# Moving work off GpSimd and out of the row layout in a four-layer graph kernel

**Trace summary.** The page is one execution under the profiler, slowest core; times in us unless marked ns, Lnnn a source line. Parts: engine busy times, 40 slices in busy tenths (PEclk is TensorE's granted clock), DMA queues, the critical chain, the costliest instruction groups (busy, mean ns, idle before and its releaser), DMA issues.

```text
span 842.3 us, 6609 instructions
## 1 busy us (share of the span) xinstructions
PE 518.8 (62%) x1860; PEld 305.1 (36%) x1860; DVE 539.5 (64%) x1513; ACT 302.0 (36%) x357; POOL 515.6 (61%) x513
## 2 busy tenths in 40 slices
PE   1236475699977999979797466334335433653142
PEld 1212134244435565534245455223224322442131
DVE  2098946519899654989133774638957587566653
ACT  0259462156940341497644031012222122131221
POOL 6999549986677231766300646757767677677630
PEclk8568555599997999999798658566666656666555
DMA  8977840189966111499501131112212212122100
GB/s 348 406 220 322 360 178 1 67 331 401 376 277 214 52 67 40 164 410 394 200 14 38 55 88 48 47 40 55 53 47 47 54 48 55 42 53 56 44 18 6
DMA packets 35035, 120.72 MB, mean 143 GB/s; under 512 B 9014, under 2 KB 21748, under 8 KB 25972
## 3 DMA queue, kind: packets, MB, share of 16 engines
q1 hardware_dynamic: 20258, 80.99, 24.9%
q0 software_dynamic: 9888, 38.44, 14.3%
q10 hardware_dynamic: 4846, 0.80, 0.7%
HBM read 114.66 MB, written 5.55 MB: 143 GB/s over the span
## 4 chain that ended last, share of the span: by engine, by line
PE 23%; DVE 20%; POOL 20%; DMA 13%; issue 10%; another core or an unknown queue 8%; ACT 5%; SPq 0%; POOLq 0%; ACTq 0%
PE ps L115 22%; POOL X L926 15%; DMA ring<-in_adjT_dram 9%; DMA rows<-in_adj_dram 4%; DVE agg L1810 4%; DVE I L1515 3%; DVE G L1807 2%; DVE V L1525 2%; ACT G L1142 2%; POOL G L916 2%; DVE G L1801 1%; DVE st L1734 1%; POOL look L948 1%; DVE t L1752 1%
## 5 line engine op out<-in xcount | busy, mean ns | idle before, releaser
L916 POOL DMA_INDIRECT G<-near,IX x176 | 172.9, 983 | 64.0 <-issue 50.8
L926 POOL TENSOR_TENSOR X<-X,ring 128x2708 f32<-128x2708 f32 (+1 forms) x22 | 130.0, 5911 | 25.9 <-DMA ring<-in_adjT_dram 23.0
L115 PE MATMUL ps<-ring,xT_s 128*128 128x512 f32 (+2 forms) x264 | 115.0, 579 | 10.0 <-DMA ring<-in_adjT_dram 10.0
L115 PE MATMUL ps<-ring,hwu 128*128 128x512 f32 (+3 forms) x264 | 117.2, 598 | 1.0 <-ACT hwu L1023 1.0
L115 PE MATMUL ps<-ident,agg 128*128 128x128 f32 (+1 forms) x44 | 15.8, 456 | 145.9 <-DVE agg L1810 106.4
L1515 DVE FIND_INDEX8 I<-V,rows 128x8 uint32<-128x340 f32 (+2 forms) x176 | 88.1, 504 | 0.0
L1525 DVE MAX8 V<-rows 128x8 f32<-128x340 f32 (+2 forms) x176 | 85.5, 496 | 0.8
L1807 DVE TENSOR_TENSOR G<-G,T 128x1152 f32<-128x1152 f32 (+1 forms) x22 | 29.8, 1356 | 75.0 <-ACT G L1142 68.2
L115 PEld LDWEIGHTS ps<-ring,hwu 128*128 128x128 f32 (+1 forms) x264 | 52.2, 208 | 66.0 <-issue 64.7
L1030 ACT ACTIVATE binT<-ring 128x2708 bf16<-128x2708 f32 (+1 forms) x22 | 54.0, 2455 | 41.9 <-PE ps L115 35.9
L115 PEld LDWEIGHTS ps<-ring,xT_s 128*128 128x128 f32 (+1 forms) x264 | 47.3, 200 | 58.7 <-issue 46.0
(11 more groups left out here) (239 smaller groups left out, 1003.5 us busy)
## 6 DMA issues: line engine op xcount, KB each, us to landing
ring<-in_adjT_dram SPq DMA_DIRECT2D x48, 1354.0 KB, 12.6
rows<-in_adj_dram POOLq DMA_DIRECT2D x17, 1354.0 KB, 8.2
rows<-in_adj_dram SPq DMA_DIRECT2D x4, 1354.0 KB, 10.5
G<-near,IX POOLq DMA_INDIRECT x176
xT_s<-in_xT_dram SPq DMA_DIRECT2D x1, 1354.0 KB, 6.3
near<-hwu SPq DMA_DIRECT2D x1, 1344.0 KB
out_dram<-yo SPq DMA_DIRECT2D x21, 64.0 KB
near2f<-hwu SPq DMA_DIRECT2D x5, 256.0 KB
```

The lines of the kernel that those rows point to most:

```text
L115: return pe.matmul(dst, lhsT, rhs, start=start, stop=stop, skip_group_check=True)
L916: pool.indirect_dma_start(out=dst, out_offset=None, in_=table, in_offset=bass.IndirectOffsetOnAxis(ap=index, axis=0), engine_sem=o_g).then ...
L926: pool.tensor_tensor(S[0:rn(j), 0:N], S[0:rn(j), 0:N], ring[0:rn(j), j % RING, :], ALU.add).then_inc(o_S, 1)
```

**Starting point.**

| what | value |
|---|---|
| profiled execution | 843.99 us, span 842.3 us, mean granted clock 0.734 |
| PE, DVE, ACT, POOL busy | 518.8, 539.5, 302.0, 515.6 us |
| chain that ended last | PE 23%, DVE 20%, POOL 20%, DMA 13%, issue 10% |
| of it POOL X L926 | 15% |
| POOL adding `S` (L926) | 22 instructions, 5911 ns each, 130.0 us busy |
| ring loads by SyncE's queue | 1354 KB each, 12.6 us from issue to landing (median) |
| moved, in slices of 21 us from the start | 348 406 220 322 360 178 1 67 331 401 376 277 214 52 GB/s |

**Computes.**

```python
def L0(h, adj, W, a):                     # D = 128, N = 2708
    hw = h @ W
    pos, neg = (adj > 0), (adj < 0)       # as float
    h_plus, h_minus = pos @ hw, neg @ hw
    a1, a2 = a[:128], a[128:]
    e_plus  = leaky_relu(h_plus @ a1 + h_minus @ a2, 0.2)
    e_minus = leaky_relu(h_minus @ a1 + h_plus @ a2, 0.2)
    scores = where(adj > 0, e_plus[None, :], -9e15)
    scores = where(adj < 0, e_minus[None, :], scores)
    return (softmax(scores, axis=1) * adj) @ hw

def L1(H, A, W, b):
    A_t = A + eye(N)
    D_inv = A_t.sum(axis=1) ** -0.5
    return relu((D_inv[:, None] * A_t * D_inv[None, :]) @ (H @ W.T + b))

x = layernorm(x + L0(x, adj, W0, a0))
x = layernorm(x + L1(x, adj, W1, b1))
x = layernorm(x + L2(x, adj, W2, a2))     # attention with 4 heads over the neighbours
x = layernorm(x + L3(x, adj, ...))        # gelu messages summed over the neighbours, update, layernorm
```

**Change tried.** The sums `S` on GpSimd are gone; the row sums of layer 1 are the sum of the 64 candidates that VectorE keeps of each row, and the diagonal. They come in two parts, blocks below `AHEAD` (now 15) and the rest, which ScalarE scales into `hw1` ahead of its block 14 of layer 1 (`scaled_late`). The scores of layer 0 are accumulated with the signs as the stationary operand and `u3` as the moving one, 22 products of 4 columns for each block in place of 6 of up to 512, so that they lie with nodes on partitions; the copies, and the 22 small products after them, go. The 20 small loads of later weights are issued by GpSimd and no longer by ScalarE; the diagonal is loaded by SyncE after the first pass.

```diff
 RING = 8
 ROWS = 2
 EARLY = 4
-AHEAD = 13
+AHEAD = 15
+LATE = 14
 TAIL = 7
 TAIL1 = 6
 TOP = 8
...
             for j in range(NB):
                 if j >= RING:
                     sp.wait_ge(c_sg, j - RING + 1)
-                    sp.wait_ge(o_S, j - RING + 2)
                 load_ring(j)
                 if j in (1, 4, 9, 13):
                     load_rows((1, 4, 9, 13).index(j))
-                if j == RING - 1:
+                if j == NB - 8:
                     sp.wait_ge(c_hw, 8)
                     sp.dma_start(bass.AP(near0.tensor, 0, [[D, P], [P * D, NB - 1], [1, D]]), hwu[:, 0:NB - 1, 0:D]).then_inc(s_xl, 16)
                     sp.dma_start(near0[P * (NB - 1):N, :], hwu[0:LAST, NB - 1, 0:D]).then_inc(s_xl, 16)
+            sp.dma_start(diag[:, 0:NB - 1], bass.AP(adj.tensor, 0, [[N + 1, P], [P * (N + 1), NB - 1], [1, 1]]),
+                         allow_slow_non_contiguous=True).then_inc(s_diag, 16)
+            sp.dma_start(diag[0:LAST, NB - 1:NB], bass.AP(adj.tensor, P * (NB - 1) * (N + 1), [[N + 1, LAST], [1, 1]]),
+                         allow_slow_non_contiguous=True).then_inc(s_diag, 16)
             for p in range(NB - RING):
                 sp.wait_ge(p_l0, p + 1)
                 sp.wait_ge(c_sg, NB + p + 1)
-                if p < RING:
-                    sp.wait_ge(o_S, NB - RING + p + 2)
                 load_ring(NB - RING - 1 - p)
-            sp.wait_ge(p_sum, 1)
             sp.dma_start(X[:, 0:NB - 1, :], bass.AP(x.tensor, 0, [[D, P], [P * D, NB - 1], [1, D]])).then_inc(s_xl, 16)
             sp.dma_start(X[0:LAST, NB - 1, :], x[P * (NB - 1):N, :]).then_inc(s_xl, 16)
...
                                         in_offset=bass.IndirectOffsetOnAxis(ap=index, axis=0), engine_sem=o_g).then_inc(signal, 16)
-            half = NB - RING
-            pool.memset(found[:, :], 0.0).then_inc(o_S, 1)
-            for k in range(NB):
-                j = k if k < half else NB - 1 - (k - half)
-                pool.wait_ge(s_ring[j % RING], in_first(j))
-                pool.wait_ge(o_S, k + 1)
-                pool.tensor_tensor(S[0:rn(j), 0:N], S[0:rn(j), 0:N], ring[0:rn(j), j % RING, :], ALU.add).then_inc(o_S, 1)
+            for dst, src in [(w2c[:, 0:D], w2), (w2T_s, w2T), (w1T_s[:, :], w1T), (w3c[:, 0:D], wdT),
+                             (w3c[:, D:2 * D], wsT), (w3c[:, 2 * D:3 * D], u1T), (u2T_s[:, :], u2T),
+                             (b1_b[:, :], b1.partition_broadcast(P)), (b3_b[:, 0:D], msg_b.partition_broadcast(P)),
+                             (b3_b[:, D:2 * D], upd_b.partition_broadcast(P)),
+                             (lnw_b[:, :], ln_w.partition_broadcast(P)), (lnb_b[:, :], ln_b.partition_broadcast(P))]:
+                pool.dma_start(dst, src).then_inc(s_w2, 16)
+            for c in range(2):
+                for g in range(HEADS):
+                    pool.dma_start(a2_s[HD * g:HD * g + HD, HEADS * c + g:HEADS * c + g + 1],
+                                   a2[HD * c:HD * c + HD].rearrange("(d a) -> d a", a=1)).then_inc(s_w2, 16)
+            pool.memset(found[:, :], 0.0)
             for n in range(NB):
...
         @block.scalar
         def _(act):
             act.wait_ge(v_set, 1)
-            for dst, src in [(w1T_s[:, :], w1T), (w2c[:, 0:D], w2), (w2T_s, w2T), (w3c[:, 0:D], wdT),
-                             (w3c[:, D:2 * D], wsT), (w3c[:, 2 * D:3 * D], u1T), (u2T_s[:, :], u2T),
-                             (b1_b[:, :], b1.partition_broadcast(P)), (b3_b[:, 0:D], msg_b.partition_broadcast(P)),
-                             (b3_b[:, D:2 * D], upd_b.partition_broadcast(P)),
-                             (lnw_b[:, :], ln_w.partition_broadcast(P)), (lnb_b[:, :], ln_b.partition_broadcast(P))]:
-                act.dma_start(dst, src).then_inc(s_w2, 16)
-            for c in range(2):
-                for g in range(HEADS):
-                    act.dma_start(a2_s[HD * g:HD * g + HD, HEADS * c + g:HEADS * c + g + 1],
-                                  a2[HD * c:HD * c + HD].rearrange("(d a) -> d a", a=1)).then_inc(s_w2, 16)
-
             for g in range(8):
                 act.wait_ge(p_hw, g + 1)
...
             for j in range(NB):
-                if j == 2:
-                    act.dma_start(diag[:, 0:NB - 1], bass.AP(adj.tensor, 0, [[N + 1, P], [P * (N + 1), NB - 1], [1, 1]]),
-                                  allow_slow_non_contiguous=True).then_inc(s_diag, 16)
-                    act.dma_start(diag[0:LAST, NB - 1:NB], bass.AP(adj.tensor, P * (NB - 1) * (N + 1), [[N + 1, LAST], [1, 1]]),
-                                  allow_slow_non_contiguous=True).then_inc(s_diag, 16)
                 act.wait_ge(s_ring[j % RING], in_first(j))
                 if j >= 2:
                     act.wait_ge(p_e, j - 1)
                 act.activation(binT[0:rn(j), j % 2, :], ring[0:rn(j), j % RING, :], ACT.Sign).then_inc(c_sg, 1)
-            for c in range(0, CH, 2):
-                at, m = chunks[c]
-                act.wait_ge(p_eT, c + 1)
-                act.activation(xT_s[0:4, at:at + m], ps[0:4, at:at + m], ACT.Copy).then_inc(c_eT, 1)
             act.wait_ge(v_e, 4)
             act.activation(wts[:, 0, :], ee[:, 0, :], ACT.Exp, bias=nmx0[:, 0:1]).then_inc(c_w, 1)
             act.wait_ge(c_w, 1)
...
                 act.wait_ge(p_hw1, c + 1)
                 act.wait_ge(v_rs, 2)
                 for q, n in enumerate(blocks_of(c)):
-                    last = act.activation(hw1[0:rn(n), n, :], bank(c, q * D, D)[0:rn(n), :], ACT.Copy, scale=dinv[0:rn(n), 1, n:n + 1])
+                    scale = dinv[0:rn(n), 1, n:n + 1] if n < AHEAD else 1.0
+                    last = act.activation(hw1[0:rn(n), n, :], bank(c, q * D, D)[0:rn(n), :], ACT.Copy, scale=scale)
+                last.then_inc(c_hw1, 1)
+
+            def scaled_late():
+
+                act.wait_ge(v_rs, 3)
+                act.activation(dinv[:, 0, AHEAD:NB], dinv[:, 0, AHEAD:NB], ACT.Sqrt, bias=ones[:, 0:1]).then_inc(c_dinv, 1)
+                act.wait_ge(v_rs, 4)
+                act.wait_ge(c_hw1, CH)
+                for n in range(AHEAD, NB):
+                    last = act.activation(hw1[0:rn(n), n, :], hw1[0:rn(n), n, :], ACT.Copy, scale=dinv[0:rn(n), 1, n:n + 1])
                 last.then_inc(c_hw1, 1)
             for s in range(SLOTS):
...
                     act.activation(zsb[0:32, 1, :], bank(7)[0:32, :], ACT.Copy).then_inc(c_zs, 1)
                     act.activation(zsb[32:64, 1, 0:chunks[5][1]], bank(7, 0, chunks[5][1])[32:64, :], ACT.Copy).then_inc(c_zs, 1)
                     act.wait_ge(v_rs, 1)
-                    act.activation(dinv[:, 0, :], dinv[:, 0, :], ACT.Sqrt, bias=ones[:, 0:1]).then_inc(c_dinv, 1)
+                    act.activation(dinv[:, 0, 0:AHEAD], dinv[:, 0, 0:AHEAD], ACT.Sqrt, bias=ones[:, 0:1]).then_inc(c_dinv, 1)
                 if 0 <= s - 3 < CH:
                     transposed_copy(0, s - 3, p_hw1, 1)
                 if 0 <= s - 4 < CH:
...
             for j in range(NB):
+                if j == LATE:
+                    scaled_late()
                 act.wait_ge(s_ring[j % RING], in_layer1(j))
                 if j >= 2:
                     act.wait_ge(c_neg, j - 1)
...
                 last.then_inc(p_hw, 1)
+            pe.wait_ge(v_set, 1)
+            zeros = w3[:, 0:4, :].rearrange("p n w -> p (n w)")
+            mm(pe, bank(0, 0, 4 * NB), zeros, zeros[:, 0:4 * NB], True, False)
             pe.wait_ge(v_u3, 1)
             for j in range(NB):
                 pe.wait_ge(c_sg, j + 1)
-                for c, (at, m) in enumerate(chunks):
-                    last = mm(pe, ps[0:4, at:at + m], u3[0:rn(j), j, :], binT[0:rn(j), j % 2, at:at + m], j == 0, j == NB - 1)
-                    if j == NB - 1:
-                        last.then_inc(p_eT, 1)
-                if j < NB - 1:
-                    last.then_inc(p_e, 1)
+                for i in range(NB):
+                    last = mm(pe, bank(0, 4 * i, 4)[0:rn(i), :], binT[0:rn(j), j % 2, i * P:i * P + rn(i)], u3[0:rn(j), j, :], False, j == NB - 1)
+                last.then_inc(p_e if j < NB - 1 else p_ecol, 1)
                 if j == 8:
                     pe.wait_ge(s_w2, 16 * 20)
                     mm(pe, bank(7, 0, 2 * HEADS), w2T_s, a2_s[:, :], True, True).then_inc(p_w2a, 1)
                     pe.wait_ge(v_w2a, 2)
                     mm(pe, bank(7, 8, 1), ones[:, :], wa_sum[:, :], True, True).then_inc(p_w2a, 1)
-            pe.wait_ge(c_eT, CH // 2)
-            pe.wait_ge(v_eT, CH // 2)
-            for n in range(NB):
-                last = mm(pe, bank(6, 2 * n, 2)[0:rn(n), :], xT_s[0:4, own_columns(n)], sel[:, :], True, True)
-            last.then_inc(p_ecol, 1)
-            pe.wait_ge(k_set, 17)
+            pe.wait_ge(k_set, 16)
             pe.wait_ge(v_e, 1)
             mm(pe, bank(7, 0, P)[0:2, :], emx[:, :], ident[:, :], True, True).then_inc(p_gm, 1)
             pe.wait_ge(v_e, 3)
...
                 if s == 0:
                     assert issued == NB
```

(64 more changed lines are left out.)

**Outcome.** The edit saved 5.9% of the run time.

The kernel after took 788.23 us (median of 6 runs, 783.54 to 793.57) against 843.18 us of the kernel before (median of 6): a ratio of 0.9407, 95% interval 0.936 to 0.9453. The forecast was 804 us, 780 to 829. The profiled execution took 788.67 us, its span is 786.9 us.

A forecast was written before the change was run, and what follows sets the result against it. Transfers bound the first pass, then VectorE's extraction delays layer 0's first copies, to 231 us in place of 272; afterwards little changes. That gives 41 us: 844 - 41, and a little from the median, is about 804 us, range 780 to 829.

The forecast's parts named there:

- the first pass would be bound by transfers: First pass, sums gone: 30 transfers of 1.39 MB at 360 to 400 GB/s take 104 to 115 us.
- layer 0's product start near 121 us: After the first pass: last signs, products and the scores' chain add about 8 us; start near 121 instead of 142.5 us.
- The rival that the 484 small products would cost 0.35 us each: First pass: no overlap, so 168 us; product 0 starts near 200, kernel ends about 885 us; chance of slower 0.03.
- The path that was taken for the last one: Before layer 0's first copies: VectorE's extraction ends last, so copies can start at 231 us in place of 272.
- VectorE's term: Extraction before layer 0's first copies: eleven blocks at 8.6 us each, 95 us, with some 12 us of waits.
- The term of TensorE: Layer 0's product: at 4.5 us a block, TensorE has finished its 22 blocks at about 220 us.
- The step that was left out: Layer 1: loses nothing, as the late blocks should be extracted some 25 us ahead of product 15.

**Why the prediction was right, and where it was wrong.**

The main cause of the 55 us is that GpSimd no longer adds up the matrix for the row sums. With these 22 additions put back into the changed kernel, and nothing else, it took 831.2 us in place of 788.2, 43 us more (some 36 by the ratios to the kernel before). Taken out alone from the kernel before they give 27.5 us (814.7 us, about 25 by the ratio). They work in two ways:

- Their end held back the row loads that GpSimd issues behind them. Before, they ended at 165 us, and these loads began at 178.6 us; VectorE's nine blocks ended at 272 us, and only then could ScalarE copy the first sums of layer 0. In the kernel after the loads began at 73.8 us, and VectorE had done eleven blocks by 223 us. With the additions put back, these ended at 157 us, VectorE's eleven blocks at 277 us, and TensorE stood idle for 35.0 us.
- While they ran, VectorE's small instructions on 22 columns took up to 5.8 us, the length of an addition; without them 0.2 us. With additions of 4.70 us such an instruction took up to 4.72 us. From the end of the last signs of the first pass to the last of the three parts of layer 0's weights it took 39 us before (120.1 to 159.1 us), 19.5 us with only the additions left out (113.4 to 132.9 us), and 6 us after (115.3 to 121.2 us). So 19.5 of these 33 us are the additions' and 13.6 the new layout's. The Trainium skill, SBUF — State Buffer, "Who interferes with whom", says that VectorE and GpSimd share one pair of ports under an exclusive lock held for the whole instruction, for copies and casts in a two-port mode and for operations with two SBUF inputs. The trace agrees: a cast that started at 147.21 us ended at 153.00, and the addition beside it at 152.94.

Point by point:

- That the first pass would be bound by transfers and layer 0's product start near 121 us held: 349 to 423 GB/s moved from 20 to 100 us, the last signs ended at 115.3 us and the product started at 120.5.
- The rival that the 484 small products would cost 0.35 us each is refuted. One block's 22 products with their weight loads took 0.83 us together, 0.04 us each, at a granted clock of 0.50 (1.2 GHz). The 0.35 us were the mean from start to end of one f32 product, and these overlap: 44 of them took 9.3 us, 0.21 us each. The Trainium skill, TensorE: Matmul & The Clock Gate, "Weight-path perf modes — Fast Weight Load (FWL) and DoubleRow", says that a fast weight load is used where there are 128 weights and the input is not f32. The trace agrees in so far as 22 bf16 loads took 0.74 us, 34 ns each, and the 264 f32 loads of layer 0's product 51.3 us, 194 ns each.
- The path that was taken for the last one was wrong. VectorE's eleven blocks were to end last and let ScalarE copy the first sums of layer 0 at 231 us, with TensorE done at about 220. VectorE's term was good: 107 us for eleven blocks and waits, measured 102 us (121.0 to 223.3), and the copy started at 226.3 us. But TensorE was last, and its next step, the transposition of these sums, came at 236.4 us.
- The term of TensorE, 22 blocks of 4.5 us each, 99 us in all, was too small: it took 116 us up to the transposition. The first fifteen blocks took 88 us, 10.3 and 6.7 us for the first two and 5.3 to 5.7 us for each of the others; the kernel before already shows 5.28 us from one such block to the next (167.92 to 173.20 us). Then TensorE waited 8.1 us for the last signs, which waited for a ring block, while the transfers ran at some 400 GB/s (140 to 200 us). The last 20 us are 28 products of the remaining seven blocks and the small products of the softmax sums. So the gain up to the transposition was 36.8 us (273.2 to 236.4) where 41 were forecast.
- The step that was left out: layer 1 would lose nothing. It gained 12.7 us (175.3 to 162.6 us from that transposition to its end). Extracting fifteen row blocks in place of thirteen ahead of it leaves fewer row loads beside layer 1's ring loads. With this constant changed alone, in the kernel before without additions, the stretch shrank from 170.6 to 160.6 us and TensorE's waits for the ring fell from 9.6 to 4.4 us. The time fell from 814.7 to 807.1 us, on two chips and with intervals that overlap. Leaving out the additions had already taken it from 175.3 to 170.6 us; why is not shown.
- The result lies 16 us below the forecast. By the spans 55.4 us were gained and 41 forecast: 4 us less than forecast before the transposition, 12.7 more in layer 1, and 5.9 more in layers 2 and 3, which is 14; the rest lies between spans and medians. The 5.9 us have no cause that was shown. That the missed path cost only 4 us is luck: TensorE came out 16 us later than forecast, at 236.4 us, yet only 5 us behind the 231 us taken for VectorE and ScalarE.
- The other parts of the change are small. The layout of the scores with nodes on partitions saves 13.6 us of the chain between the last signs and layer 0's product (18.7 and 5.2 us). With four rows again in the kernel after, the product started 9.8 us later, the transposition came 8.6 us later, and it took 800.2 us, a difference that its runs (787.7 to 805.0 us) do not resolve. The products that read the sums, 6.75 us in the kernel before without additions, went with the row sums from the candidates. The 20 small loads of later weights, moved to GpSimd's queue, are worth nothing that was resolved (790.5 us with them on ScalarE), though the signs begin 24 us earlier.

That the additions cost 43 us in one kernel and 27.5 in the other is no contradiction. Before, TensorE was itself ready only at 268.8 us and waited 4.5 us for the copy, so two paths were nearly level, and without additions TensorE, with its products over the sums, was next at 256.5 us. In the changed kernel fifteen blocks lie ahead of the copy, so VectorE's path behind the additions is longer while TensorE's is shorter (ready at 244.4 us with the additions put back).

**What to carry to other kernels.**

An engine that runs a long job beside the main path is to be judged by what it issues behind it: here GpSimd's additions were no input of the next stage, yet row loads in its program order, and VectorE's small instructions while it worked, made them the chain. When such a job goes, look for the next limit on each engine in that stage. Read its price per block from a stretch in which it ran without a wait, and count what it does behind its last block. Then look at the stages behind it: loads that now come earlier no longer compete there. A constant like the number of blocks done ahead has to be chosen again after each such change.

**What the runs showed that was not expected.**

- GpSimd's f32 addition of 128 x 2708 took 4.70 us when both inputs were the same buffer, which held zeros, and 5.90 us with two buffers. Whether the values play a part was not separated.
- A start 6 us earlier of a product that reads a ring can vanish: started at 126.5 or 120.5 us, it let the first transposition come at 236.6 or 236.4 us.
- Layers 2 and 3, the same work in all eight kernels, took from 384.5 to 394.5 us. So a difference of up to 10 us between two profiled spans of this kernel shows nothing by itself; the stretches ahead of that part have to be read one by one.
